# Narrow products of a recurrent attention step: four column tiles of 32 become two of 64

## What was changed

Three loops over four quadrants of 32 columns become loops over two halves of 64 columns. Tiles of PSUM, operands, semaphores and the order of the groups stay. L785, the tails' transpose, stays in tiles of 32, as do gates, scores, tail values and values.

```diff
+            def half_of(n):
+                return slice(64 * n, 64 * n + 64)
+
             def quadrant(n):
                 return slice(32 * n, 32 * n + 32)
...
-                for q in range(J):
-                    mm(ps_atT[g][quadrant(q), :], wh[:, quadrant(q)], of_h, start=is_last, stop=False,
+                for n in range(2):
+                    mm(ps_atT[g][half_of(n), :], wh[:, half_of(n)], of_h, start=is_last, stop=False,
                        skip_group_check=True)
...
                 pe.wait_ge(s_ex, k + 1)
-                for q in range(J):
-                    mm(ps_a[g][quadrant(q), 0:NB], expo[g][:, quadrant(q)], sel, start=True, stop=True,
+                for n in range(2):
+                    mm(ps_a[g][half_of(n), 0:NB], expo[g][:, half_of(n)], sel, start=True, stop=True,
                        skip_group_check=True)
...
                 pe.wait_ge(s_vs[g], k // G + 1)
-                for q in range(J):
-                    last = mm(ps_atT[g][quadrant(q), :], vs[g][:, quadrant(q)], sel, start=False, stop=True,
+                for n in range(2):
+                    last = mm(ps_atT[g][half_of(n), :], vs[g][:, half_of(n)], sel, start=False, stop=True,
                               skip_group_check=True)
```

## The program it belongs to

```python
# x (64, 128, 128) = (B, T, D); ctx (64, 77, 128) = (B, S, C); all float32
def attend(h):
    q = h @ Wq.T
    scores = einsum('bc,bsc->bs', q, context)
    alpha = softmax(scores)
    ctx = einsum('bs,bsc->bc', alpha, context)
    return tanh(concatenate([ctx, h]) @ Wout.T + b_out)

def step(carry, x_t):                      # 128 steps, one after the other
    h, c, attn = carry
    gates = concatenate([x_t, attn]) @ W_ih.T + b_ih + h @ W_hh.T + b_hh
    i, f, g, o = split(gates, 4)
    c = sigmoid(f) * c + sigmoid(i) * tanh(g)
    h = sigmoid(o) * tanh(c)
    attn = attend(h)
    return (h, c, attn), attn

x = x + scan(step over layernorm(x))
x = x + mixture(layernorm(x))              # 8 experts, the 2 best per batch row, gelu
```

## The kernel as it stood

| | before |
|---|---|
| time, median of 3 | 1211.06 us |
| the profiled execution's own time | 1214.49 us |
| its span in the profile | 1212.7 us |
| TensorE matmul busy | 1117.7 us (92%), 34490 instructions |
| TensorE weight load busy | 825.7 us (68%), 34490 instructions |
| VectorE busy | 723.3 us (60%) |
| ScalarE busy | 496.6 us (41%) |
| mean granted TensorE clock | 0.996 |

### Its profile

How to read it: one execution, slowest core, us unless ns; L and a number is a source line. 1 busy time by engine, 2 the same in 40 slices (tenths; PEclk the granted TensorE clock), 3 DMA queues, 4 the chain that set the end, 5 groups by cost and what they waited for, 6 DMA issues and landing times.

```text
span 1212.7 us, 76186 instructions
## 1 busy us (share of the span) xinstructions
PE 1117.7 (92%) x34490; PEld 825.7 (68%) x34490; DVE 723.3 (60%) x3351; ACT 496.6 (41%) x1549; POOL 238.1 (20%) x584
## 2 busy tenths in 40 slices
PE   4999999999999999999999999989999999979998
PEld 2677777777777777777677777767777767744443
DVE  4456555556556555555555555555555555549998
ACT  1333333333333333333333333333333333329887
POOL 1011111111111111111111111011111111018997
PEclk9999999999999999999999999999999999989999
DMA  5000000000000000000000000000000000001222
GB/s 224 5 14 13 13 9 13 12 14 14 13 13 13 11 11 13 13 14 13 13 13 9 13 14 13 13 13 14 9 13 14 13 13 13 9 22 43 72 73 76
DMA packets 25459, 28.15 MB, mean 23 GB/s; under 512 B 3248, under 2 KB 20016, under 8 KB 24624
## 3 DMA queue, kind: packets, MB, share of 16 engines
q1 hardware_dynamic: 24416, 21.84, 5.6%
q10 hardware_dynamic: 720, 1.44, 0.3%
HBM read 19.08 MB, written 4.19 MB: 19 GB/s over the span
## 4 chain that ended last, share of the span: by engine, by line
PE 87%; issue 5%; DVE 4%; ACT 2%; DMA 2%; POOL 0%; SPq 0%; POOLq 0%
PE bank L774 24%; PE bank L799 17%; PE bank L906 9%; PE bank L792 7%; PE bank L755 7%; PE bank L764 5%; PE bank L747 4%; PE bank L807 3%; DVE aw L555 2%; PE bank L785 2%; PE bank L782 2%; PE bank L767 2%; ACT ctx_attn L431 1%; PE bank L823 1%; PE bank L744 1%
## 5 line engine op out<-in xcount | busy, mean ns | idle before, releaser
L774 PE MATMUL bank<-keys,hT 128*8 128x154 f32 (+3 forms) x8192 | 339.2, 295 | 4.6 <-issue 2.3
L799 PE MATMUL bank<-vals,aw 128*6 128x128 f32 (+3 forms) x8192 | 317.9, 273 | 12.8 <-issue 11.5
L774 PEld LDWEIGHTS bank<-keys,hT 128*8 128x8 f32 (+3 forms) x8192 | 192.0, 89 | 78.1 <-DVE hT L562 36.4
L799 PEld LDWEIGHTS bank<-vals,aw 128*2 128x2 f32 (+3 forms) x8192 | 211.7, 89 | 28.1 <-issue 25.7
L412 ACT ACTIVATE expo<-masked,neg_max 128x154 f32<-128x154 f32 x256 | 109.1, 426 | 231.3 <-DVE neg_max L542 231.3
L416 ACT ACTIVATE tg<-bank 128x128 f32<-128x128 f32 x256 | 71.2, 278 | 136.2 <-PE bank L755 135.4
L792 PE MATMUL bank<-tails,aw 128*8 128x128 f32 x2048 | 111.0, 274 | 17.2 <-issue 1.7
L755 PE MATMUL bank<-wg,ctx_attn 128*32 128x128 f32 x2032 | 112.1, 279 | 13.5 <-issue 1.4
L555 DVE TENSOR_TENSOR aw<-bank,cst 128x64 f32<-128x64 f32 x256 | 57.6, 225 | 105.6 <-PE bank L785 96.2
L764 PE MATMUL bank<-wg,hT 128*32 128x128 f32 x2032 | 114.1, 273 | 4.3 <-issue 3.8
L431 ACT ACTIVATE ctx_attn<-bank,bo 128x32 f32<-128x32 f32 x256 | 73.8, 288 | 105.6 <-PE bank L807 105.0
(11 more groups left out here) (102 smaller groups left out, 1782.5 us busy)
## 6 DMA issues: line engine op xcount, KB each, us to landing
ctx_attn<-in_ctx_dup SPq DMA_DIRECT2D x4, 1024.0 KB, 13.1
xb<-in_x_tbd SPq DMA_DIRECT2D x64, 64.0 KB, 1.9
xo<-in_x_tbd SPq DMA_DIRECT2D x16, 256.0 KB, 2.7
out<-res SPq DMA_DIRECT2D x16, 256.0 KB, 2.0
xa<-in_x_tbd SPq DMA_DIRECT2D x63, 64.0 KB, 2.7
wf<-in_w_gates ACTq DMA_DIRECT2D x1, 832.0 KB, 12.5
ew<-in_expert_w SPq DMA_DIRECT2D x1, 512.0 KB, 15.1
bi<-in_b_ih ACTq DMA_DIRECT2D x1, 256.0 KB, 4.2
```

The source lines that it names most:

```text
L774: last = mm(ps_row[g][rows_of(j, width), :], pair_of(hT[g], j * NP + i, i), keys[:, g * J * NP + j * NP + i, :], start=(i == NP - 1), stop ...
L799: last = mm(ps_val[g][rows_of(j, width), :], pair_of(aw[g], j * NP + i, i), vals[:, g * J * NP + j * NP + i, :], start=False, stop=(i == 0 ...
```

## Measured

Run time went up by 7.3%.

The changed kernel takes 1297.04 us (1296.90 to 1297.27, four runs) against 1210.56 us (1203.42 to 1212.35) for the kernel before in the same comparison: ratio 1.0726, 95% interval 1.0683 to 1.077, so 86 us slower. In the forecast's terms: inside the range of 1198 to 1330 us, 13 us above its point.

What follows compares the result with a forecast made beforehand. The prediction took TensorE to bound the kernel: 1211 us, plus 81 us for changes of tile width, minus 8 us for fewer instructions, gave 1284 us, range 1198 to 1330 us.

Steps and rivals of the forecast that it cites:

- TensorE sets the time: Whole kernel: TensorE is busy 1117.7 of 1212.7 us and holds 87% of the chain that ended last.
- Nothing comes off the 0.06 us of a narrow group: Narrow groups in the recurrence: two tiles of 64 stream the same 32 elements per product, so no time is saved there.
- The price, 81 us: Recurrence steps: eight unhidden changes of tile width at 0.08 us each, 127 times, add 81 us.
- Two places of the set-up: Set-up matmuls: 0.90 us between groups on tiles of 32, 1.03 us from tiles of 64 to full width.
- the nine changes: Each step: four excursions with two width changes each, plus one where product and transpose stand beside the full-width transpose.
- the one counted as hidden: One width change per step, said to hide in the wait before the tail values, which start 0.61 us after L785.
- The saving, 8 us: Instruction issue: 9% fewer instructions take 5 us off 61 us of stalls; groups beginning right after a wait give perhaps 3 us.
- The strongest way to the other side: Recurrence: tiles of 64 and 32 follow without drain, giving 1203 or 1195 us; faster by over 1% had chance 0.17.

## Looking back

### Why the prediction was right, with two terms wrong that cancelled

**The cause.** The kernel became 86 us slower because of the changes of tile width. The recurrence runs on column tiles of 32, and the change puts six groups on tiles of 64 into each step: four alone and two side by side. Each change of tile width on TensorE costs 0.10 to 0.11 us, and on the way in the load side does nothing for 0.2 us. A lone group costs 0.29 to 0.31 us, the pair 0.05 us, together some 1.25 us per step, of which 1.21 us show in the length of the step, 154 us in all; 77 us of stalls that went away pay half of it back. With half of the narrow products left out, so that instructions and tiles were as few as in the changed kernel but all tiles 32 wide, the kernel took 1144.55 us, on a chip where the kernel before took 1192.34 us. With the changed products merely reordered, so that two of the 64-wide groups stand together and two changes of width per step fall away, it took 1272.43 us in place of 1297.04 us, and its step 8.57 us in place of 8.755 us. So the changes of width are the main cause. The second part of the price is in the group itself: on two tiles of 64, 0.14 us until a neighbour of the same width starts, against 0.06 us on four tiles of 32. The Trainium skill, TensorEngine Tiling (Array Packing), Key Properties, has it that changing the mode drains the engine while changing the tile does not; the trace agrees for 32 to 64 and back: load and matmul of the next group start at one instant (616.01 us), where before the loads ran 0.07 us ahead. Whether the engine drains as a whole or a tile waits only for those that it overlaps, no run tells: two tiles of 64 cover all four of 32.

**TensorE sets the time.** Right: its share of the chain of waits went from 87% to 92%.

**"Nothing comes off the 0.06 us of a narrow group."** Right, though too mild: the group grew to 0.14 us. The reason given, that both forms stream the same 32 elements, does not carry: with each 64-wide product cut into two of 16 elements the group took 0.35 us in place of 0.24 us, 27 ns per further load and matmul. On tiles of 64 the number of these pairs counts, not the elements.

**The price, 81 us.** Too low by almost half: 1.21 us per step, 154 us over 127 steps. Two places of the set-up had given up to 0.13 us per change, and the prediction cut that to 0.08 us on the guess that 64 to 32 is cheaper than to the full width. It hardly is: the matmuls before a narrow group take 0.11 us longer until it starts, and leaving it costs about 0.10 us (0.24 us against 0.14 us beside a neighbour of the same width). Also left out was the group's own 0.08 us. Of the nine changes, the one counted as hidden was not: the transpose of the tails, on which VectorE's aw waits, stands behind the change, so aw came later too, and the wait stayed 0.5 us long (0.54 us before, 0.53 us after, from the last values to the tail values). What did hide was elsewhere: where product and transpose of group 1 stand together, the transpose had waited for vs before, and the pair cost about 0.05 us.

**The saving, 8 us.** Far too low: about 77 us. The prediction took 9% off the stalls for 9% fewer instructions. The stalls in which TensorE gets no instruction do not go by the number of instructions; they grow with the rate at which TensorE would start them. Measured per step:

| kernel | instructions per us of an undisturbed step | stalls per step |
|---|---|---|
| before | 70 | 0.61 us |
| only the output product 64 wide | 65 | 0.16 us |
| half of the narrow products left out, tiles of 32 | 64 | 0.07 us |
| changed, 64-wide products cut into two of 16 | 56 | none |
| changed | 55 | none |

The three rows between the first and the last are from another chip; the kernel before took 1192.34 us there, 18 us less than here. The fourth row has as many instructions as the first and no stall, which rules out that they go by number.

What stalls is the supply of instructions, which comes in blocks of 256. That can be read from where the stalls stand in the trace of the kernel before, if matmuls and loads are counted in the order of their starts. Between 300 and 900 us there are 43 gaps of over 0.5 us in which neither a matmul nor a load starts, and all 43 fall on the same place in the count, once every 256 instructions; no gap elsewhere is longer than 0.48 us. The stretch has 154 such places, and the instruction queue moved 154 packets in it. The gaps at these places sum to 46.1 us, 0.62 us per step, as much as the stalls of the table; in the changed kernel they sum to 2.2 us. In all, the queue moved 271 packets before and 247 after, and the 6144 matmuls and loads that went are exactly 24 times 256. The Trainium skill, Runtime: NRT & Kernel Launch, Instruction fetch mechanics, says that instructions come in blocks of 256 and that the cost of fetching them is mostly hidden; the packets and the places of the gaps agree with the blocks, and the 0.61 us per step speak against "hidden" at this rate.

The rate can be understood from this too. Where two blocks in a row came at least 0.3 us late, they started 3.5 to 5.1 us apart, 4.1 us in the mean (52 cases). An undisturbed step uses up 256 instructions in 3.64 us in the kernel before, and in 4.65 us in the changed one. What makes a block late was not found, and no run changed the supply itself.

**The sum.** 1211 + 81 - 8 gave 1284 us; 1211 + 154 - 77 gives 1288 us, against 1297 us measured. Of the rest, 6 us lie outside the steps, and the traced execution of the kernel before, from which the 77 us come, was 4 us slower than the median. The point was near by luck: the price was short by 73 us and the saving by 69 us. The strongest way to the other side, tiles of both widths following one another without a drain, did not come about.

**A part alone.** With only the output weights' product 64 wide the kernel took 1214.55 us, ratio 1.0209 to the kernel before on that chip. A step cost 0.41 us more without stalls, and 0.16 us of stalls were left. How many that chip had before was not traced; if its 18 us are fewer stalls, 0.47 us per step is the estimate, and some 0.3 us of them went. Adding the parts of a change one by one would mislead, since the first of them use up the stalls.

### What to carry to other kernels

Keep one tile width through a loop, or gather the groups of another width so that they stand together: here a narrow group alone among groups of another width cost some 0.3 us each time, and one reordering gave back 24 us. Look in the profile for time that TensorE spends waiting for nothing, and count the instructions from one such stall to the next: here it was 256 or a multiple of it, which told the supply of instructions from everything else. Where it is a matter of instruction rate, a change that only slows the engine gets part of its cost back, and one that takes instructions away without changing the width gains more than its share, up to the undisturbed step. Before discounting a measured price on a guess, try the sum at full price too.

### What the runs showed of the hardware

- TensorE can stall for instructions, and here every long stall of the steps stood between two blocks of 256 of them: in the kernel before, 154 block ends between 300 and 900 us cost 46.1 us, up to 1.0 us in one. At 70 instructions per us this took 0.61 us of a step of 8.15 us; at 55 or 56 per us there was next to nothing.
- Four instructions on two tiles of 32 took as long (0.06 us) as eight on four tiles, and a step as long (7.52 against 7.54 us): here tiles side by side were free, so the narrower tiling had no overhead for the change to save.
- The spread between runs went with the stalls. The kernel before ranged over 8.9 us in four runs and its steps from 7.54 to 9.29 us; the kernel with only the output product 64 wide, which still stalls, over 10.4 us; the changed kernel, without stalls, over 0.37 us, its steps from 8.74 to 8.76 us; the reordered one over 2.2 us.
- A further load and matmul on a tile of 64 cost 27 ns, with 16 moving elements each.
